# Attention products five tiles behind the scores, casting loads in pieces, and feed-forward loads spaced out

### Which function is being tuned?

```python
# x: (16, 2048, 1024), 16 heads of 64
q, k, v = split(einsum('btc,fc->btf', x, w_qkv))
p = softplus(q @ k.T * 64 ** -0.5) ** 2 * causal
out = (p / (p.sum(-1, keepdims=True) + 1e-9)) @ v
x = layernorm(x + out @ w_proj.T + b_proj)

Wq = clip(round(W / s), -128, 127) * s        # s = max|W| / 127, for both weights
# linear(x) = x @ Wq.T + b + 2 * (x @ A.T) @ B.T
x = layernorm(x + linear_proj(gelu(linear_fc(x))))   # 1024 -> 4096 -> 1024
```

### Which lines change?

- The product with V follows the scores five units behind, not three, and `a_ph` has six buffers, not four. The square stays two units behind.
- To make room, the LoRA operands are folded: each half lies on partitions of its own, 64 apart, and is loaded and scaled in two pieces (six instead of five). The three rows of the output bias move to another tile.
- The casting loads of the V weights (for the second sequence), of the second sequence's rows `a_xT` and of the output weights `a_wo` are cut into 8, 4 and 16 pieces, issued some ticks apart.
- The feed-forward loads of the last window were issued at ticks 1 to 9 behind its Q and K chains. They are now issued at ticks 1 to 36: the four blocks of `b_Wfc` 7 apart, the two transposed loads at 12 and 26, the blocks of `b_Wp` at 30, 34 and 36.
- The last four blocks of `b_Wfc` are issued once the last division of attention has been issued, not ahead of it.

```diff
-        a_ph = at("a_ph", 4 * 1024, BF16, R3 + 8192)
-        a_nd = at("a_nd", 2 * 1024, F32, R3 + 16384)
-        a_bc = at("a_bc", 1024, F32, R3 + 24576)
-        a_lo2 = at("a_lo2", 4096, BF16, R3 + 28672)
+        a_ph = at("a_ph", 6 * 1024, BF16, R3 + 8192)
+        a_nd = at("a_nd", 2 * 1024, F32, R3 + 20480)
+        a_bc = at("a_bc", 1024, F32, R3 + 28672)
+        a_lo2 = at("a_lo2", 2048, BF16, R3 + 32768)
...
         a_lo1 = at("a_lo1", 1024, BF16, R7)
...
+        def in_parts(sem, dst, src, n, step, after):
+            c = dst.shape[1] // n
+            end = sem.n + 16 * n
+            def part(i):
+                P.dma("gpsimd", sem, lambda E: E.dma_start(
+                    out=dst[:, i * c:(i + 1) * c], in_=src[:, i * c:(i + 1) * c]),
+                    waits=after if i == 0 else ())
+            part(0)
+            for i in range(1, n):
+                after_ticks(i * step, lambda i=i: part(i))
+            return (sem, end)
         def load_wqk(gp, after=()):
             pr, sl = gp % NP, gp % 2
             k_wqk[gp] = P.dma("gpsimd", msem(f"wqk{sl}"), lambda E: E.dma_start(
                 out=a_wqk[:, sl * 2048:(sl + 1) * 2048], in_=d_wqk[pr, :, :]), waits=after)
-        def load_wv(s, hf, after=()):
-            k_wv[(s, hf)] = P.dma("gpsimd", msem("wv"), lambda E: E.dma_start(
-                out=a_wv[:, :], in_=d_wv[hf, :, :]), waits=after)
-        def load_xT(s, tg, after=()):
-            k_xT[(s, tg)] = P.dma("gpsimd", msem(f"xT{tg}"), lambda E: E.dma_start(
-                out=a_xT[:, tg * 4096:(tg + 1) * 4096], in_=d_xT[s, tg, :, :]), waits=after)
+        def load_wv(s, hf, after=(), n=1, step=0):
+            k_wv[(s, hf)] = in_parts(msem("wv"), a_wv[:, :], d_wv[hf, :, :], n, step, after)
+        def load_xT(s, tg, after=(), n=1, step=0):
+            k_xT[(s, tg)] = in_parts(
+                msem(f"xT{tg}"), a_xT[:, tg * 4096:(tg + 1) * 4096], d_xT[s, tg, :, :], n, step, after)
         load_wqk(0)
...
-            k_lo.append(P.dma("gpsimd", msem("afc"), lambda E: E.dma_start(
-                out=a_lo1[0:16, :], in_=d_afc)))
-            k_lo.append(P.dma("gpsimd", msem("apj"), lambda E: E.dma_start(
-                out=a_lo2[32:48, :], in_=d_apj)))
-            k_wo.append(P.dma("gpsimd", msem("wo"), lambda E: E.dma_start(out=a_wo[:, :], in_=d_wo)))
+            for h in range(2):
+                k_lo.append(P.dma("gpsimd", msem(f"afc{h}"), lambda E, h=h: E.dma_start(
+                    out=a_lo1[64 * h:64 * h + 16, :], in_=d_afc)))
+                k_lo.append(P.dma("gpsimd", msem(f"apj{h}"), lambda E, h=h: E.dma_start(
+                    out=a_lo2[64 * h + 32:64 * h + 48, :], in_=d_apj[:, h * 2048:(h + 1) * 2048])))
+            k_wo.append(in_parts(msem("wo"), a_wo[:, :], d_wo, 16, 5, ()))
             k_b32 = P.dma("sync", msem("b32"), lambda E: E.dma_start(
                 out=g_b32[64:67, :], in_=d_bo.broadcast_to([3, C])))
...
-            t = cast(a_lo1[64:67, :], b, [t])
-            t = cast(a_lo1[64:66, :], g_bm16[64:66, :], [t])
-            t = cast(a_lo1[64:65, :], g_b16[64:65, :], [t])
+            t = cast(g_b3[64:67, :], b, [t])
+            t = cast(g_b3[64:66, :], g_bm16[64:66, :], [t])
+            t = cast(g_b3[64:65, :], g_b16[64:65, :], [t])
             k_bo.append(t)
...
             w_src.append((d_wpF[i * 128:(i + 1) * 128, :], 0, 128))
         for i in range(4):
-            w_src.append((d_bfcT[:, i * 1024:(i + 1) * 1024], 0, 16))
-        w_src.append((d_bpjT, 32, 16))
+            w_src.append((d_bfcT[:, i * 1024:(i + 1) * 1024], 64 * (i // 2), 16))
+        for h in range(2):
+            w_src.append((d_bpjT, 64 * h + 32, 16))
         for i in range(64):
...
             o = w_take(k)
             if i < 4:
-                dst, p0, c = a_lo2[0:16, i * 1024:(i + 1) * 1024], 0, 2
+                p0, c = 64 * (i // 2), 2
+                dst = a_lo2[p0:p0 + 16, (i % 2) * 1024:(i % 2 + 1) * 1024]
             else:
-                dst, p0, c = a_lo1[32:48, :], 32, 3
+                p0, c = 64 * (i - 4) + 32, 3
+                dst = a_lo1[p0:p0 + 16, :]
             t = P.op("vector", lambda E: E.tensor_scalar(
                 dst, a_w[p0:p0 + 16, o:o + 1024], g_scl[p0:p0 + 16, c:c + 1], None, ALU.mult),
...
                 cc = (i % 4) * 2 + hf
-                lt, rt = a_lo1[0:16, cc * 128:(cc + 1) * 128], a_lo2[0:16, (i // 4) * 512:(i // 4 + 1) * 512]
+                p0 = 64 * (i // 16)
+                lt, rt = a_lo1[p0:p0 + 16, cc * 128:(cc + 1) * 128], a_lo2[p0:p0 + 16, (i // 4 % 4) * 512:(i // 4 % 4 + 1) * 512]
             else:
                 f = i - 32
-                lt, rt = a_lo2[32:48, f * 128:(f + 1) * 128], a_lo1[32:48, hf * 512:(hf + 1) * 512]
+                p0, c0 = 64 * (f // 16) + 32, (f % 16) * 128
+                lt, rt = a_lo2[p0:p0 + 16, c0:c0 + 128], a_lo1[p0:p0 + 16, hf * 512:(hf + 1) * 512]
             tp = P.op("tensor", lambda E: E.matmul(ps, lt, rt, start=True, stop=True),
-                      waits=[lo_tok[0], k_lo[0], k_lo[1], free])
+                      waits=[lo_tok[0], free] + k_lo)
...
-        ph_av = [None] * 4
...
-            q = u % 4
+            q = u % 6
...
+                        ps, g_one[64:67, :], g_b3[64:67, oh * 512:(oh + 1) * 512],
                         start=True, stop=False), waits=[k_bo[0], k_one, free], sig=False)
...
-                                1, tg, after=[xT_pe[(0, tg)]])))
+                                1, tg, after=[xT_pe[(0, tg)]], n=4, step=2)))
...
+                load_wv(1, 0, after=[v_pe[(0, 1)]], n=8, step=6)
             if gp == 8:
-                load_wv(1, 1, after=[v_pe[(1, 0)]])
+                load_wv(1, 1, after=[v_pe[(1, 0)]], n=8, step=4)
         def ffn_loads():
             for fb in range(4):
-                after_ticks(1 + fb, lambda fb=fb: load_wfc(fb, [xT_pe[(1, fb)]]))
-            after_ticks(5, lambda: load_wp(26, 30, [qk_pe[15]]))
-            after_ticks(6, lambda: load_wp(30, 32, [v_pe[(1, 1)]]))
-            after_ticks(7, lambda: load_wp(14, 16, [proj_pe[0]]))
+                after_ticks(1 + 7 * fb, lambda fb=fb: load_wfc(fb, [xT_pe[(1, fb)]]))
+            after_ticks(30, lambda: load_wp(26, 30, [qk_pe[15]]))
+            after_ticks(34, lambda: load_wp(30, 32, [v_pe[(1, 1)]]))
+            after_ticks(36, lambda: load_wp(14, 16, [proj_pe[0]]))
             for g in range(2):
-                after_ticks(8 + g, lambda g=g: load_x1T(
+                after_ticks(12 + 14 * g, lambda g=g: load_x1T(
                     g, [wb_st[0], wb_st[1], w_free[0], w_free[1], w_free[2]]))
         wfc_tok = {}
...
+        for u in range(NU + 5):
             if u < NU:
...
-            if u >= 3:
-                emit_av(u - 3)
+            if u >= 5:
+                emit_av(u - 5)
         assert mg["done"] == 128 and all(c.key[0] == "proj" for c in chains)
-        for fb in range(4, FB):
-            load_wfc(fb, [ph_av[(NU - 1) % 4]])
+        last_av = ph_av[(NU - 1) % 6]
         fc_free = [s_read[0], s_read[0], s_read[1], s_read[1]]
         pj_bank = [ps_a[:, 0:512], ps_a[:, 512:1024], ps_f[:, 0:512], ps_f[:, 512:1024]]
         h_tok = {}
...
+            if (1, NP - 1, 3) in o_tok and 4 not in wfc_tok:
+                for fb in range(4, FB):
+                    load_wfc(fb, [last_av])
             if all(k in o_tok for k in c.after):
                 chains.popleft()
                 for k, _ in enumerate(c.gen):
```

More of the change, by code:

```diff
@@ L186, in build_program @@
         a_nd2 = at("a_nd2", 1024, F32, R6)
+        g_b3 = at("g_b3", 1024, BF16, R3 + 28672)
         a_lo1 = at("a_lo1", 1024, BF16, R7)
@@ L501, in quant_round @@
                 return
-            k = 69 + i
+            k = 70 + i
             o = w_take(k)
@@ L511, in merge_half @@
             i, hf = divmod(m, 2)
-            wt, sl, o = i // 32, i % 2, ((69 + i) % 3) * 1024
+            wt, sl, o = i // 32, i % 2, ((70 + i) % 3) * 1024
             if m == 0:
@@ L531, in merge_half @@
             if hf == 1:
-                w_free[(69 + i) % 3] = tb
+                w_free[(70 + i) % 3] = tb
                 dst = d_wfcb[i // 4, :, (i % 4) * 1024:(i % 4 + 1) * 1024] if wt == 0 else d_wpb[i - 32, :, :]
@@ L643, in gen @@
                     P.op("tensor", lambda E, ps=ps, oh=oh: E.matmul(
-                        ps, g_one[64:67, :], a_lo1[64:67, oh * 512:(oh + 1) * 512],
+                        ps, g_one[64:67, :], g_b3[64:67, oh * 512:(oh + 1) * 512],
                         start=True, stop=False), waits=[k_bo[0], k_one, free], sig=False)
@@ L665, in build_program @@
         proj_pe = [None]
-        ph_av = [None] * 4
+        ph_av = [None] * 6
         s_read = [None, None]
@@ L730, in emit_square @@
             s, pr, j, i, last, pieces = seq_units[u]
-            n, q = u_cols(u), u % 4
+            n, q = u_cols(u), u % 6
             ph = a_ph[:, q * 1024:(q + 1) * 1024].rearrange("p (h n) -> p h n", h=2)
@@ L871, in window @@
```

(18 more changed lines are left out.)

### What did one profiled run look like?

One profiled execution on the slowest core, in us unless ns is written; L12 is line 12 of the kernel. 1 busy time (PEld: TensorE's weight loads), 2 busy tenths in 40 slices (PEclk: granted clock), 3 DMA queues, 4 the chain that ended last, 5 costly groups with the idle time before them and its releaser, 6 DMA issues.

```text
span 2097.0 us, 26757 instructions; the slowest of 8 cores (2086.1 to 2097.0 us)
## 1 busy us (share of the span) xinstructions
PE 1918.7 (91%) x8724; PEld 761.2 (36%) x8898; DVE 1003.3 (48%) x1621; ACT 853.7 (41%) x1026; POOL 372.6 (18%) x483
## 2 busy tenths in 40 slices
PE   6897996897899999999868899999999999999998
PEld 2332332232333333322223344444444444444443
DVE  2586887875778677788757522020111111010202
ACT  2474665774433566677634420403131222213130
POOL 1121212221134221122212121010111101010201
PEclk9998998998999999999979999999999999999999
DMA  8556555456488544344396572020202020110101
GB/s 143 131 144 132 147 153 143 110 121 141 120 216 223 132 107 121 98 131 128 125 242 175 177 236 91 0 91 10 86 15 71 30 71 31 52 59 21 60 11 50
DMA packets 117886, 227.86 MB, mean 109 GB/s; under 512 B 59269, under 2 KB 59525, under 8 KB 115048
## 3 DMA queue, kind: packets, MB, share of 16 engines
q1 hardware_dynamic: 108904, 194.51, 30.9%
q0 software_dynamic: 8848, 31.63, 9.1%
HBM read 181.70 MB, written 58.98 MB: 115 GB/s over the span
## 4 chain that ended last, share of the span: by engine, by line
PE 76%; DMA 8%; DVE 8%; issue 5%; ACT 1%; POOL 1%; SPq 0%; DVEq 0%; POOLq 0%; ACTq 0%
PE ps_s L962 21%; PE ps_f L1014 10%; PE ps_a L1014 10%; PE ps_f L368 9%; PE ps_a L751 8%; PE ps_s L707 6%; PE ps_f L649 5%; PE ps_f L392 4%; DVE a_ph L733 2%; DMA a_bc<-recscr 2%; DVE a_QO L812 2%; PE ps_f L524 2%; DMA g_den<-a_nd 1%; DMA a_w<-wpF 1%; ACT a_ph L718 1%
## 5 line engine op out<-in xcount | busy, mean ns | idle before, releaser
L718 ACT ACTIVATE a_ph<-ps_s 128x1024 bf16<-128x1024 f32 (+1 forms) x576 | 559.8, 976 | 463.3 <-PE ps_s L707 461.2
L969 ACT ACTIVATE b_h<-ps_s,g_bfc,g_scl 128x512 bf16<-128x512 f32 x256 | 198.8, 777 | 645.6 <-PE ps_s L962 645.6
L962 PE MATMUL ps_s<-b_xT,b_Wfc 128*128 128x512 bf16 x2006 | 442.2, 379 | 2.2
L751 PE MATMUL ps_a<-a_ph,a_V 128*65 128x512 bf16 (+3 forms) x1280 | 347.6, 360 | 81.9 <-DVE a_ph L733 53.1
L733 DVE TENSOR_TENSOR a_ph<-a_ph 128x1024 bf16<-128x1024 bf16 (+1 forms) x576 | 380.7, 685 | 31.9 <-ACT a_ph L718 19.1
L368 PE MATMUL ps_f<-a_xT,a_wqk 128*128 128x512 bf16 x974 | 294.8, 396 | 37.5 <-DMA a_xT<-xT 17.5
L1019 DVE SCALAR_TENSOR_TENSOR g_x<-ps_a,g_scl,g_x 128x512 f32<-128x512 f32 x32 | 24.0, 751 | 569.1 <-PE ps_a L1014 569.1
L962 PEld LDWEIGHTS ps_s<-b_xT,b_Wfc 128*128 128x128 bf16 x2048 | 200.7, 98 | 242.5 <-issue 1.5
L725 POOL TENSOR_TENSOR a_ph<-a_ph,g_mask 128x256 bf16<-128x256 bf16 x256 | 200.6, 801 | 483.7 <-ACT a_ph L718 482.8
L707 PE MATMUL ps_s<-a_QO,a_K 64*128 64x512 bf16 (+3 forms) x1280 | 223.4, 362 | 2.7 <-ACT a_QO L378 2.5
L1014 PE MATMUL ps_a<-b_Wp,b_h 128*128 128x512 bf16 x1004 | 223.1, 379 | 1.2 <-ACT b_h L969 0.2
(11 more groups left out here) (57 smaller groups left out, 917.7 us busy)
## 6 DMA issues: line engine op xcount, KB each, us to landing
a_w<-wfc SPq DMA_DIRECT2D x64, 512.0 KB, 5.6
a_w<-wpF SPq DMA_DIRECT2D x64, 512.0 KB, 4.7
a_bc<-recscr SPq DMA_DIRECT2D x64, 256.0 KB, 4.6
g_x<-x SPq DMA_DIRECT2D x32, 512.0 KB, 4.3
x1scr<-g_x SPq DMA_DIRECT2D x32, 512.0 KB, 5.1
g_x<-x1scr SPq DMA_DIRECT2D x32, 512.0 KB, 3.2
out<-g_x SPq DMA_DIRECT2D x32, 512.0 KB, 2.6
a_wqk<-wqk POOLq DMA_DIRECT2D x16, 512.0 KB, 7.6
```

Of the source, the lines that this page charges most:

```text
L718: s_read[sl] = P.op("scalar", lambda E: E.activation(dst, src, AF.Softplus, scale=HS ** -0.5), waits=[tok, ph_av[q]])
L751: tok = P.op("tensor", lambda E, c0=c0, n=n, off=off, x0=x0, hd=hd, fin=fin: E.matmul(ps_a[0:65, hd * 512 + c0: hd * 512 + c0 + n], V4[:, ...
L962: tok = P.op("tensor", lambda E, cc=cc, c0=c0: E.matmul(ps, b_Wfc[:, c0:c0 + 128], b_xT[:, (g % 2) * 4096 + cc * 512:(g % 2) * 4096 + (cc ...
L969: h_tok[(g, f)] = P.op("scalar", lambda E: E.activation(b_h[:, f * 512:(f + 1) * 512], ps, AF.Gelu, bias=g_bfc[:, f:f + 1], scale=g_scl[:, ...
```

### How fast was the old version?

| | |
|---|---|
| time, median of 3 | 2100.75 us |
| the profiled execution: its own time, its span | 2098.54 us, 2097.0 us |
| spans of the 8 cores | 2086.1 to 2097.0 us |
| granted clock, mean of each core | 0.967 to 0.974 |
| PE busy | 1918.7 us (91%) |
| DVE, ACT, POOL busy | 1003.3, 853.7, 372.6 us |
| DMA | 227.86 MB, mean 109 GB/s |

### What happened to the run time?

The edit hardly moved the run time (-0.25%).

| | before | after |
|---|---|---|
| time, median of 13 | 2102.46 us | 2097.16 us |
| ratio, 95% interval | | 0.9975 [0.9966, 0.9985] |
| profiled execution: its own time | 2098.54 us | 2094.21 us |
| spans of the 8 cores, profiled execution | 2086.1 to 2097.0 us | 2069.9 to 2092.5 us |
| PE busy, slowest core | 1918.7 us (91%) | 1939.9 us (93%) |

(The trace of core 4 before the change lacks 174 matmul records, so its 91% and core 7's 93% can't be compared: on core 4 PE was busy 1918.7 us before and 1918.5 us after, on core 7 1940.8 and 1939.9 us.)

What follows compares the result with a forecast made beforehand. TensorE was taken to set the pace in attention, losing time to waits and the lower clock that follows them. The terms 40 + 13 + 15 - 13 = 55 us gave 2046 us, range 2012 to 2084.

Steps and rivals of the forecast that it cites:

- The longer lag takes 40 us off the wait for squares: Attention, product with V: a lag of three units instead of one swallows most of the 53.1 us wait; 40 us off.
- The wait for the copy of the finished sums has another cause and mostly stays: Attention: TensorE's 20.8 us wait for the copied sums was held to be unrelated to the late squares and mostly to remain.
- Spacing the feed-forward loads takes away some 13 us: Stall at 1,060 to 1,080 us: the output projection waited 13.1 us for division transfers behind the load burst; some 13 us off.
- Fewer stalls give 15 us back through the clock: Attention stalls: the clock, 0.50 to 0.74 there, is worth perhaps 15 us more when stalls are fewer.
- 13 us come back as later divisions and waits at the banks: Attention: each block's division starts about 4 us later and some waits move to the fill banks; 13 us taken back.

### Why was the prediction wrong?

**The main cause.** The longer lag took PE's wait for the squares away, and most of it came back as waits for VectorE's next products. Averaged over the eight cores, PE's wait for the square fell by 37.1 us (48.7 to 11.6), its wait for the copy of the finished sums rose by 17.4 us (22.4 to 39.8), its wait for the addition of x behind the output projection by 14.0 us (1.1 to 15.1), and its waits for copies by ScalarE by 4.9 us. PE's idle time in all fell by 9.1 us (159.6 to 150.5). Along the program the same is seen as a lead that is made and lost. At the end of the eighth pair of heads the changed kernel leads by 35.4 us (585.5 against 550.1 us, median over the cores). The next three pairs take 16.7 us of it, 14.9 us are gained up to the start of the second output projection, the last window takes 18.9 us from there to its last unit, 0.6 us go up to the feed-forward stage, and the program's end takes 3.5 us. What is left is 10.6 us on the median core of the profiled executions and 5 us in the time of the slowest core over all of them.

**"The longer lag takes 40 us off the wait for squares."** Right: it fell by 37.1 us. With the longer lag alone, all loads as before, it fell by 36.2 us, and the kernel took 0.9949 [0.9914, 0.9984] of the time before, no more than with the whole change.

**"The wait for the copy of the finished sums has another cause and mostly stays."** This step failed. It rose from 22.4 to 39.8 us, and to 40.6 us with the longer lag alone. For 25.0 of the 39.8 us VectorE was at work on other instructions and for 11.4 us on the copies themselves. So what PE waits for is largely VectorE's backlog, as it did with the squares (that both waits have this one cause is read from the traces; no run changes the backlog alone). The lag hides the backlog for the squares, which have six buffers, but the sums of a block of queries stand in one pair of PSUM banks: the next block's first product can't start before they are copied. One place shows it whole, in the changed kernel on core 0 (timeline: start, us, engine, line, operation):
```profile
185.60 0.69 DVE L296 CAST g_b<-g_b 3x1024 bf16<-3x1024 f32 x1
186.39 1.22 DVE L293 TENSOR_TENSOR g_b<-g_b,g_b 3x1024 f32<-3x1024 f32 x1
187.71 0.68 DVE L296 CAST g_bm<-g_b 3x1024 bf16<-3x1024 f32 x1
188.49 1.22 DVE L293 TENSOR_TENSOR g_b<-g_b,g_bm 3x1024 f32<-3x1024 f32 x1
189.81 0.68 DVE L296 CAST g_b<-g_b 3x1024 bf16<-3x1024 f32 x1
190.60 0.42 DVE L296 COPY g_b<-g_bm 2x1024 bf16<-2x1024 bf16 x1
191.12 0.42 DVE L296 COPY g_b<-g_b 1x1024 bf16<-1x1024 bf16 x1
191.57 0.69 DVE L788 COPY a_nd<-ps_a 65x512 f32<-65x512 f32 x1
192.29 0.69 DVE L755 TENSOR_TENSOR a_ph<-a_ph 128x1024 bf16<-128x1024 bf16 x1
192.41 0.60 PE L773 MATMUL ps_a<-a_ph,a_V 128*65 128x512 bf16 x1 [7.56 <-DVE a_nd L788]
```
Seven small instructions on at most three partitions (the split of the bias) fill 6 us of VectorE's queue, the copy comes behind them, and PE stands 7.56 us. Before the change PE lost 3.4 to 5.0 us at the same seven instructions, depending on the core. The Trainium skill's page "Perfetto Trace Analysis", section "Tensor Engine Instruction (MATMUL, LD_WEIGHTS)", calls VectorE's queue a strict FIFO; the trace agrees, the copy starts right behind the last of the seven.

**"Spacing the feed-forward loads takes away some 13 us."** The wait that was meant shrank by that much, and the step failed all the same, because other waits grew. With the loads back at their old ticks, and the longer lag and the cut loads kept, the kernel took 0.9951 [0.9930, 0.9973] of the time before, and with the spacing 0.9975 [0.9966, 0.9985]. Spacing takes the wait for the division from 24.7 to 11.7 us and starts the output projection 17.7 us earlier. (Against the kernel before it fell by only 4.5 us, from 16.2 us, since the longer lag by itself had raised it to 25.6.) But the wait for the addition of x rises from 7.8 to 15.1 us, that for the copy of the sums from 35.7 to 39.8 us, and from the start of the projection to the last unit the kernel takes 120.1 us instead of 99.8. The loads cost 14 to 20 us wherever they stand, by these stretches: from the end of the 14th pair to the last unit the kernel takes 158.4 us without them (one execution), 172.6 with the burst and 177.9 with the loads spaced; issued behind the last unit, they make PE wait 11.5 us in one place for weights, and from the last unit to the 17th feed-forward block 70.7 us go by instead of 53.9. The prediction read the stall as a matter of bunching, when it was mostly the price of the loads. The two transposed loads, each of which holds SyncE's queue for 6.3 to 8.1 us, are not the reason by themselves: with plain loads of the same bytes the time from the projection's start to the last unit is still 117.4 us. What carries part of the price to PE is the single queue of SyncE. With the stores of the first layer norm issued from GpSimd's queue instead, that time is 109.8 us, and two executions took 2083.39 and 2087.33 us against 2103.74 us or more before the change.

**"Fewer stalls give 15 us back through the clock."** They didn't. The granted clock was at its lower level (0.50, 1.2 GHz) for 122.1 us of a core's span before and for 118.3 us after (average of the cores), and PE's busy time fell by 2.0 us. The old low stretch of 0.50 is gone, and there are new ones of 0.74 to 0.79 where the new waits are.

**"13 us come back as later divisions and waits at the banks."** Right in kind and too small: the waits for the copy of the sums, for the addition of x and for ScalarE's copies came back with 36.3 us, of which the shorter waits for the division, for its sums and for the merged weights take off some 10. In the tenth and eleventh pairs of heads alone, the later place of the division costs 9 us: they took 126.8 us before, 136.2 us after, and 125.0 us with the end of the division issued two ticks earlier. That isn't a way to keep the gain, since the earlier division costs as much in other pairs and the kernel then takes 0.9989 [0.9942, 1.0036] of the time before. The ninth pair takes 7.3 us more than before (119.3 against 112.0 us), and with the stores of the first layer norm in GpSimd's queue 113.3 us.

**The cut casting loads**, for which the prediction had no term of their own, bring 12.1 us at the end of the eighth pair and 4.8 us up to the feed-forward stage, and lose 3.5 us again at the very end (below).

What stays open: which property of the loads, bytes on the DMA engines or places in the queue, makes up the 6 us or so of the last window that neither the transposed loads nor the stores account for (120.1 us against 100.9 without the loads, less 2.7 and 10.3, if these two add up); and what the folded LoRA operands do by themselves, since no run undid them alone. The gap between 10.6 us on the median core and 5 us on the slowest is in the main not the change's doing: over all executions that are compared the slowest core lies 10.0 us behind the median one after the change and 8.3 us before it (17 executions, those of the experiments), and in the profiled execution of the kernel before it lay only 3.2 us behind.

### What carries over to other kernels?

A full engine's wait for a late one is a symptom. Give one of the late engine's products more buffers, and its lateness can show at the next product that has none; here that was the copy of the sums, with its one pair of banks. So before counting a longer lag as a gain, ask what the full engine waits for next. Compare its idle time in all, and not one wait. Follow the lead along the program too, for example by the start of one instruction of each block before and after: a gain of 35 us in the middle was worth 5 us at the end. The burst of loads that stalled this kernel cost its time again when it was spread over a stage that was as tight. Transfers that wait at the head of a shared queue are worth looking for first; moving them was the one edit here that clearly gained more.

### What did the runs show of the hardware?

- At the end of the program GpSimd has a drain that took 5.8 us before the change, 6.0 us with the lag alone (65 transfers issued by GpSimd), and 9.3 us with the cut casting loads (106 transfers). The end of the program waits for it: from the end of the last matmul on, 12.6 us go by instead of 9.1, on core 0. With 32 transfers more it took 9.2 us, so it doesn't just grow with their number; the reason wasn't looked for.
- A short wait of PE can cost more than itself. In pair 9 of the changed kernel on core 0 PE waits once 2.35 us and once 2.28 us; less than 1 us behind each, the granted clock is 0.50 (the lower of its two levels, 1.2 GHz) for 3.41 us, and the mean over the pair's 68 us is 0.95. Before the change the same pair has no wait above 0.85 us in one piece and the clock is 1.00. It doesn't always happen: a wait of 2.67 us at 294 us on core 4, before the change, had no stretch at half clock behind it.
- A DMA transpose of 512 rows of 1024 in the last window holds SyncE's sequencer for 6.3 to 8.1 us over the eight cores of the changed kernel, while a plain load of the same bytes holds it for 0.33 to 0.43 us, in two of sixteen cases 0.74 and 1.58 us. Behind the burst of loads, before the change, the first of the two held it for 11.3 to 14.3 us.
